# First attention: one projection for the queries and keys of a head group, position rows loaded from a table, transposes for the softmax sums

## The chip, the cores and the metric

The kernel runs on one core of a Trainium2 chip. The metric is the device time of one execution in microseconds. The engines are named TensorE (PE in the rows, PEld for its weight loads), VectorE (DVE), ScalarE (ACT), GpSimd (POOL) and SyncE (SP, which only issues DMAs here).

## The reference

Two transformer layers on x of shape [2, 1024, 256] in float32, each an attention and a mixture of experts, with a layer norm ahead of each:

```python
x = x + L0_attn(layernorm(x))     # 16 heads of 16, ALiBi, causal
x = x + L0_ffn(layernorm(x))      # 16 experts, top 2, and a shared one
x = x + L1_attn(layernorm(x))
x = x + L1_ffn(layernorm(x))
```

The change is in the first attention:

```python
q, k, v = heads(x @ wq + bq), heads(x @ wk + bk), heads(x @ wv + bv)
scores = q @ k.T / sqrt(16) + slope[h] * (j - i)    # masked where j > i
out = softmax(scores) @ v @ wo + bo
```

## The kernel before

The first attention works in 8 steps: 4 groups of 4 heads, and for each group the two batches of 1024 tokens. `step(n, ...)` computes the scores, probabilities and outputs of step n and, woven into them, projects and prepares the queries and keys of step n + 1. Ahead of step 0 a front does the layer norm, the projection for step 0, the values V of all heads, and the row maxima of step 0. Steps 1 to 6 are three passes of a loop over two steps; step 7 prepares nothing, and a last part (kind "end") finishes the second half of step 7's outputs.

A head takes 32 rows in a projection: 16 for its dimensions, then 5 for the positions, then zeros. The position rows carry the ALiBi bias through the product of queries and keys: such rows as -a*t in the queries against 1 in the keys, with the slope split into a high part a and a low part b. A group's queries and keys need two projections (side 0 and 1), each in two chunks of 512 tokens: P0 to P3. For each, TensorE (L1374; L1397 in the front) fills the PSUM bank psX; VectorE's `with_positions` (L908) writes tq = psX + coefficient * position; ScalarE's `high_part` (L681) adds the bias and rounds to float32r into QKs; VectorE's `low_part` (L914) takes the remainder. SP's `stack` (L406 to L414) then copies the high and low parts, 32 rows per head, into the four 32-row quarters of QS (high, high, low, low) and KS (high, low, high, low) of the step's parity, so that one float32r matmul over 128 rows gives the product of both parts. That is 32 copies of 128 KB a step: it waits for both chunks of queries, copies QS for heads 0 and 1, waits for both chunks of keys, copies KS for heads 0 and 1, and then heads 2 and 3.

`max_scores` (L1293, in banks 4 and 5, 36 pieces a step, 9 per head, from slot 7 on) computes the scores once for their row maxima, which VectorE takes (L921). `turn` transposes the maxima, `negate` (L932 to L937) negates and splits them, and SP's `neg_rows` (L420) writes them into row 20 of the first and third quarter of QS. Then `scores` (L1313), exp on ScalarE (L673) and `values` (L1329) run in 24 slots. Column 16 of each head in VS is 1, so row 16 of a head's 32 output rows is the softmax sum.

psX is shared by everything that is woven in; `X_AT` gives the slots, and `x_ready` and `x_used` are counted through in the order of `ORDERS`:

```python
X_AT = {-1: "P0", 0: "P1", 1: "P2", 2: "P3", 3: "S1", 5: "B1", 7: "W1a",
        9: "W1b", 13: "S0", 15: "B0", 17: "W0a", 19: "W0b"}
```

S (`sums`, L1338) moves the sum rows of the output oT into 16 columns by matmuls against the matrix `spread`; VectorE takes reciprocals (L942) and repeats them 32 times (rb, L944); B (`spread_out`, L1345) turns them back by matmuls against the identity; VectorE multiplies (L949); W (`out_rows`, L1353) multiplies by wo and VectorE adds to X (L955). S1, B1, W1a and W1b belong to the second half of the queries of the step before; they are absent in step 0. S0, B0, W0a and W0b belong to the step's own first half.

In the front VectorE adds the biases into the coefficients (L862, L863) behind the layer norm. GpSimd adds bo to all of X (L537) and then copies a group's values into VS before each step (`stage`, L545); in the loop that waits for the last values matmuls of the step before, because it writes the buffer that they read. In the first attention GpSimd issues no DMA.

## Time and profile before

| | us |
|---|---|
| median of 3 runs | 1884.2 |
| lowest and highest run | 1876.94, 1887.46 |
| profiled execution | 1882.54 |
| its span | 1880.5 |
| granted TensorE clock, mean | 0.95 |
| TensorE matmul busy | 1688.7 (90%) |
| VectorE busy | 1044.9 (56%) |
| ScalarE busy | 743.2 (40%) |
| GpSimd busy | 573.1 (30%) |

The times of rows are microseconds from the start of the span. A matmul of float32 shows as two instructions; their ends are modelled, so that neighbours overlap in the rows, and the distance from start to start is the better measure. The granted clock is a share of 2.4 GHz: 0.5 is the level of 1.2 GHz.

### The profile page before, as it was taken

The numbers are of one execution on the slowest core, as the hardware profiler recorded it, in microseconds if no ns is written. First come the engines' busy times: TensorE is split into PE (matmuls) and PEld (weight loads), VectorE is DVE, ScalarE is ACT, GpSimd is POOL, SyncE is SP. The second block draws the span as 40 slices with busy tenths as digits, with TensorE's granted clock in tenths as the row PEclk, the third lists the DMA queues.
The fourth block names the chain that finished last, engine by engine and source line by source line (L and its number), as shares of the span: only waits on it lengthen the run. The fifth ranks groups of instructions, "written<-read, shape, count | busy, mean of one in ns | idle before, by whom it ended". The sixth has DMA issues, their size and how long they took to land.

```text
span 1880.5 us, 30102 instructions
## 1 busy us (share of the span) xinstructions
PE 1688.7 (90%) x9328; PEld 1135.1 (60%) x9329; DVE 1044.9 (56%) x2121; ACT 743.2 (40%) x1628; POOL 573.1 (30%) x568
## 2 busy tenths in 40 slices
PE   3888889888988899876999998999899999689998
PEld 2544545454547766643666666676676667477666
DVE  7645565556616533465666665666566665464335
ACT  1033334433342133223555554555455555122332
POOL 2000000000000167406454544454445441003771
PEclk9789999999986999987999999999999999779999
DMA  3343134421308023420111121111010110441335
GB/s 110 84 97 84 35 70 89 96 64 34 88 1 253 17 93 97 128 77 0 37 12 18 13 36 14 18 13 36 14 18 12 36 15 12 132 130 46 97 98 162
DMA packets 96774, 117.01 MB, mean 62 GB/s; under 512 B 51534, under 2 KB 78288, under 8 KB 95664
## 3 DMA queue, kind: packets, MB, share of 16 engines
q1 hardware_dynamic: 87440, 90.34, 20.3%
q0 software_dynamic: 9216, 25.18, 4.4%
q8 instruction: 64, 1.05, 0.3%
q14 instruction: 54, 0.44, 0.3%
HBM read 62.65 MB, written 19.01 MB: 43 GB/s over the span
## 4 chain that ended last, share of the span: by engine, by line
PE 64%; DVE 11%; DMA 11%; issue 7%; POOL 3%; SPq 2%; ACT 1%; DVEq 0%; POOLq 0%; ACTq 0%
PE PS L1472 10%; PE PS L1508 7%; DMA rows<-rc 7%; PE PS L1620 6%; PE PS L1645 5%; PE PS L1632 4%; PE PS L1575 4%; PE PS L1293 4%; DVE MXP L921 3%; PE PS L1329 3%; PE PS L1313 3%; PE PS L1595 3%; PE PS L1374 2%; PE PS L1495 2%; PE PS L1353 2%
## 5 line engine op out<-in xcount | busy, mean ns | idle before, releaser
L1173 DVE TENSOR_REDUCE mneg<-PS 128x1 f32<-128x128 f32 (+7 forms) x256 | 192.8, 754 | 220.4 <-PE PS L1623 217.9
L784 ACT ACTIVATE P<-PS,mneg 128x128 f32<-128x128 f32 (+7 forms) x256 | 189.9, 742 | 143.4 <-DVE mneg L1173 140.9
L673 ACT ACTIVATE PT<-PS 128x1024 f32<-128x1024 f32 (+1 forms) x192 | 153.7, 808 | 222.6 <-PE PS L1317 133.4
L921 DVE TENSOR_REDUCE MXP<-PS 128x4 f32<-128x512 f32 x288 | 188.8, 687 | 42.2 <-PE PS L1295 40.5
L1632 PE MATMUL PS<-ident,P 128*128 128x128 f32 x1152 | 179.5, 280 | 14.3 <-ACT P L784 7.0
L563 POOL DMA_INDIRECT xs<-xrows,src_row x96 | 93.2, 971 | 309.3 <-DVE wS L1113 259.4
L1293 PE MATMUL PS<-KS,QS 128*128 128x512 f32 (+3 forms) x384 | 154.4, 457 | 30.1 <-DVE MXP L921 17.7
L1620 PE MATMUL PS<-KH,QH 128*128 128x512 f32 (+3 forms) x384 | 155.0, 458 | 20.6 <-issue 10.2
L720 ACT ACTIVATE sg<-PS 128x176 f32<-128x176 f32 x160 | 50.8, 318 | 299.0 <-PE PS L1472 297.3
L1508 PE MATMUL PS<-W,hT 88*128 (+1 forms) x640 | 168.7, 387 | 0.0
L792 ACT ACTIVATE PT<-PS 128x512 f32<-128x512 f32 (+1 forms) x192 | 104.5, 544 | 107.4 <-PE PS L1632 105.0
L1645 PE MATMUL PS<-PT,CA 128*64 128x256 f32 (+1 forms) x1280 | 143.3, 367 | 1.4 <-DVE PT L1180 0.8
L1632 PEld LDWEIGHTS PS<-ident,P 128*128 128x128 f32 x1152 | 124.5, 142 | 31.1 <-issue 11.3
L1472 PE MATMUL PS<-W,xTs 128*128 x384 | 135.1, 474 | 5.7 <-issue 5.7
L599 POOL TENSOR_TENSOR F<-r,rope 128x512 f32<-128x512 f32 x80 | 110.9, 1386 | 87.6 <-ACT r L770 85.7
L1022 DVE TENSOR_TENSOR hb<-sg,PS 128x176 f32<-128x176 f32 x160 | 53.9, 337 | 150.3 <-ACT sg L720 88.0
L545 POOL COPY VS<-V 128x64 f32 (+1 forms) x64 | 12.7, 251 | 408.6 <-PE PS L1329 382.6
L602 POOL TENSOR_TENSOR F<-F,r 128x512 f32<-128x512 f32 x80 | 103.5, 1294 | 96.9 <-DVE r L1166 95.1
L1313 PE MATMUL PS<-QS,KS 128*128 128x512 f32 (+2 forms) x384 | 119.9, 399 | 13.0 <-DMA QS<-mh 12.8
L1575 PE MATMUL PS<-XT,WQ 128*128 128x512 f32 x256 | 129.3, 629 | 2.5 <-ACT r L770 2.5
L1293 PEld LDWEIGHTS PS<-KS,QS 128*128 128x128 f32 x384 | 78.9, 207 | 74.8 <-DVE MXP L921 59.4
L1508 PEld LDWEIGHTS PS<-W,hT 88*128 88x128 f32 x640 | 111.8, 195 | 9.6
(170 smaller groups left out, 3124.9 us busy)
## 6 DMA issues: line engine op xcount, KB each, us to landing
W<-in_w_dram SPq DMA_DIRECT2D x6, 2816.0 KB
QS<-QKs SPq DMA_DIRECT2D x128, 128.0 KB, 2.4
KS<-QKs SPq DMA_DIRECT2D x128, 128.0 KB, 2.4
yg<-yrows SPq DMA_DIRECT2D x32, 256.0 KB, 4.9
NB<-rows SPq DMA_DIRECT2D x128, 64.0 KB, 3.4
xrows<-XN SPq DMA_DIRECT2D x2, 2048.0 KB, 29.1
wqn<-in_wqn_dram SPq DMA_DIRECT2D x5, 512.0 KB, 3.8
wog<-in_wog_dram SPq DMA_DIRECT2D x5, 512.0 KB, 4.4
```

Source lines behind the costliest of these rows:

```text
L673: nc.scalar.activation(PT[:, s % 4, :, lo:QC], PS[:, 2 * (s % 2):2 * (s % 2) + 2, lo:QC], ACT.Exp, scale=0.25).then_inc(a0["probs"], 1)
L784: nc.scalar.activation(P1[:, s % 4, 0:unit_width(s)], scored, ACT.Exp, bias=mneg1[:, s % 4:s % 4 + 1], accum_out=sum1[:, j % 2, 2 * h + i: ...
L921: nc.vector.reduce_max(MXP[:, h, 4 * u:4 * u + 4], PS[:, 4 + i % 2, :].rearrange("p (b k) -> p b k", k=P), AXX).then_inc(a0["max_taken"], 1)
L1173: nc.vector.reduce_max(mneg1[:, s % 4:s % 4 + 1], scored, AXX, negate=True).then_inc(a1["maxed"], 1)
L1293: last = nc.tensor.matmul(out, QS[:, par, h, qt * P:(qt + 1) * P], KS[:, par, h, k0 * P:(k0 + blocks) * P], start=True, stop=not diag)
L1313: last = nc.tensor.matmul(PS[:, bank, wide(lo):QC], KS[:, par, h, kt * P:(kt + 1) * P], QS[:, par, h, qc * QC + wide(lo):(qc + 1) * QC], s ...
L1472: last = nc.tensor.matmul(PS[:, b, 0:2 * HID], x[kc], w[kc], start=(kc == 0), stop=(kc == 1))
L1508: last = nc.tensor.matmul(PS[:, 6 + b, 0:D], hT[:, b, half, :], w[half], start=(half == 0), stop=(half == 1))
L1575: last = nc.tensor.matmul(bank, WQ[:, heads + "ab".index(use[1]), kc, :], XT[:, kc, lo:lo + QC], start=(kc == 0), stop=(kc == 1))
L1620: nc.tensor.matmul(PS[:, bank, at:at + width], q[:, p, h, queries], k[:, b, k0:k0 + width], start=start, stop=(q is QL and bank != parts[- ...
L1632: last = nc.tensor.transpose(PS[:, 4 + t % 2, k * P:(k + 1) * P], P1[:, u % 4, (k0 + k) * P:(k0 + k + 1) * P], ident[:])
L1645: last = nc.tensor.matmul(psO[64 * h:64 * h + 64, lo:2 * P], CA[:, b * TB + kt, :], PT1[:, j % 2, h, kt, lo:2 * P], start=(kt == 0), stop= ...
```

## The change

- wqk holds, per head, 16 columns of queries and 16 of keys, so that one projection gives both for a group. It has two chunks, P0 and P1, at slots -1 and 1. P2 and P3 are gone.
- ScalarE's `high_part` reads psX and adds the bias; VectorE's `low_part` reads psX too, and its end frees the bank. tq, `with_positions`, the table of positions and the coefficients are gone, with VectorE's two adds in the front.
- `stack` waits for the end of P1's low part. Its 32 copies have 16 rows (64 KB) each, and go head by head: four of QS, four of KS.
- The position rows (16 to 20 of each quarter) come from a new table c_rows in DRAM: for each group and side four DMAs of 5 rows by 4096 columns, issued on GpSimd's queue behind the staging of the same step (`positions`). Row 20 is zero in the table where the negated maxima come later. TensorE waits for them (`rows_in`) ahead of max score 0.
- The rows from 21 to 31 are no longer written by copies. ScalarE clears QS and KS of both parities ahead of the layer norm's copies, four instructions over 128 x 4096.
- S and B are transposes now; S turns all 32 rows of each head, and the reciprocal reads every 32nd column from column 16.

```diff
-        FRONT = ["P0", "P1", "P2", "P3"]
+        FRONT = ["P0", "P1"]
...
-        X_AT = {-1: "P0", 0: "P1", 1: "P2", 2: "P3", 3: "S1", 5: "B1", 7: "W1a", 9: "W1b", 13: "S0", 15: "B0", 17: "W0a", 19: "W0b"}
+        X_AT = {-1: "P0", 1: "P1", 3: "S1", 5: "B1", 7: "W1a", 9: "W1b", 13: "S0", 15: "B0", 17: "W0a", 19: "W0b"}
...
+            def stack(n, par, kind, at):
+
+                sp.wait_ge(a0["x_used"], x_index(at, "P1", kind) + 1)
+                for h in range(4):
+                    for side, dst, part in ((0, QS, (0, 0, 1, 1)), (1, KS, (0, 1, 0, 1))):
+                        src = QK[32 * h + 16 * side:32 * h + 16 * side + 16]
+                        for quarter in range(4):
+                            sp.dma_start(dst[32 * quarter:32 * quarter + 16, par, h, :].bitcast(F32), src[:, part[quarter], :].bitcast(F32)).then_inc(copied[par][h], 16)
...
-                sp.wait_ge(a0["x_ready"], x_index(2 * k + 2, "P3", 1) + 1)
                 sp.dma_start(wqk[:], A["wqk"][bass.ds(g, 1)].rearrange("a p b c -> p (a b) c")).then_inc(a0["w_in"], 16)
...
+            def positions(g, par):
+
+                for side, dst in ((0, QS), (1, KS)):
+                    for quarter in range(4):
+                        at = 8 * g + 4 * side + quarter
+                        src = A["c_rows"][at] if isinstance(g, int) else A["c_rows"][bass.ds(at, 1)].rearrange("a r n -> (a r) n")
+                        nc.gpsimd.dma_start(dst[32 * quarter + 16:32 * quarter + 21, par, :, :].rearrange("p h t -> p (h t)"), src.bitcast(F32R)).then_inc(rows_in[par], 16)
+
             nc.gpsimd.memset(VS[:], 0.0).then_inc(pool_ready, 1)
+            for par in range(2):
+                pool.wait_ge(cleared, 2 * par + 2)
+                positions(0, par)
...
                 stage(2 * k + 2, g, 0)
+                positions(g, 0)
...
                 stage(2 * k + 3, g, 1)
+                positions(g, 1)
...
+            act.wait_ge(ident_in, 16)
+            for par in range(2):
+                for stacked in (QS, KS):
+                    nc.scalar.activation(stacked[:, par].rearrange("p h t -> p (h t)"), ident[:, 0:1].to_broadcast([P, 4 * SEQ]), ACT.Copy, scale=0.0).then_inc(cleared, 1)
...
+            def high_part(n, c, par, kind, at):
+
+                act.wait_ge(a0["cg"], n + 1)
+                act.wait_ge(a0["x_ready"], x_index(at, f"P{c}", kind) + 1)
+                nc.scalar.activation(QK[:, 0, c * QC:(c + 1) * QC], psX, ACT.Identity, bias=cg[:, par, :]).then_inc(a0["hi_ready"], 1)
...
-                nc.vector.tensor_tensor(coef[:, :, 0], coef[:, :, 0], bqk[:, :, 0], ALU.add).then_inc(coef_ready, 1)
-                nc.vector.tensor_tensor(coef[:, :, 2], coef[:, :, 2], bqk[:, :, 1], ALU.add).then_inc(coef_ready, 1)
-                dve.wait_ge(coef_ready, 2)
...
+            def low_part(n, c, par, kind, at):
+
+                cols = slice(c * QC, (c + 1) * QC)
+                dve.wait_ge(a0["hi_ready"], 2 * n + c + 1)
+                nc.vector.scalar_tensor_tensor(QK[:, 1, cols], psX, cg[:, par, :], QK[:, 0, cols].bitcast(F32), ALU.add, ALU.subtract).then_inc(a0["x_used"], 1)
...
-                nc.vector.reciprocal(rc[:], psX[:, 0:16]).then_inc(a0["x_used"], 1)
+                nc.vector.reciprocal(rc[:], psX[:, 16:QC:32]).then_inc(a0["x_used"], 1)
...
                 if i % NB == 0:
                     pe.wait_ge(copied[par][i // NB], k_round)
+                if i == 0:
+                    pe.wait_ge(rows_in[par], k_round)
...
-                    last = nc.tensor.matmul(psX[:, 4 * t:4 * t + 4], oT[:, t * P:(t + 1) * P], spread[:, 0:P:32], start=True, stop=True)
+                    last = nc.tensor.transpose(psX[:, t * P:(t + 1) * P], oT[:, t * P:(t + 1) * P], ident[:])
...
-                    last = nc.tensor.matmul(psX[:, t * P:(t + 1) * P], rb[:, 4 * t:4 * t + 4, :].rearrange("p a b -> p (a b)"), ident[:], start=True, stop=True)
+                    last = nc.tensor.transpose(psX[:, t * P:(t + 1) * P], rb[:, 4 * t:4 * t + 4, :].rearrange("p a b -> p (a b)"), ident[:])
```

## Rows read from the trace of the kernel before

**Rows 1.** The first line of the page.

```profile
span 1880.5 us, 30102 instructions
```

**Rows 2.** Stretches: start:end and length, busy time (count) of each engine, clock, DMA.

```profile
62.55:95.60 33.05, 27.37 (x82) 15.15 (x82) 24.90 (x46) 0.00 (x0) 2.89 (x16) 0.60 0.15 33
...
281.56:341.50 59.94, 53.82 (x323) 30.09 (x322) 36.00 (x66) 23.00 (x30) 1.61 (x8) 1.00 0.32 71
...
563.00:1880.00 1317.00, 1211.54 (x6665) 864.89 (x6664) 721.25 (x1483) 553.80 (x1379) 549.36 (x497) 0.95 0.23 58
```

**Rows 3.** The chain of waits in one loop step: start, us, what.

```profile
281.56 1.79 PE PS L1374 x4
...
287.00 1.98 PE PS L1374 x4
...
290.46 1.00 PE PS L1338 x8
...
292.12 0.75 DVE QKs L914
...
294.07 0.59 SPq L414
...
294.71 2.39 DMA KS<-QKs
...
315.89 1.10 PE PS L1345 x8
```

**Rows 4.** The front in order of time: start, us, engine, line, idle before.

```profile
21.40 1.97 PE L1272 MATMUL PS<-ident,XN 128*128 128x128 f32 x8 [3.55 <-DVE XN L889]
...
27.68 8.87 POOL L537 TENSOR_TENSOR X<-X,bob 128x4096 f32<-128x4096 f32 x1 [24.86 <-DVE XN L889]
27.77 8.80 DVE L862 TENSOR_TENSOR coef<-coef,bqk 128x4 f32<-128x4 f32 x1
...
28.69 3.40 PE L1397 MATMUL PS<-XT,wqk 128*128 128x512 f32 x4
...
38.52 3.66 PE L1397 MATMUL PS<-XT,wqk 128*128 128x512 f32 x4 [6.44 <-DVE tq L908]
...
47.79 13.98 PE L1406 MATMUL PS<-wv,XT 128*128 128x256 f32 x64
...
62.55 0.50 PE L1293 MATMUL PS<-KS,QS 128*128 128x512 f32 x1 [0.78 <-DVE V L991]
```

**Rows 5.** TensorE in order of time: P0, scores 0, and max score 0 of two steps.

```profile
116.07 0.50 PE L1293 MATMUL PS<-KS,QS 128*128 128x512 f32 x1 [2.92 <-DMA KS<-QKs]
...
277.27 1.98 PE L1374 MATMUL PS<-XT,wqk 128*128 128x512 f32 x4 [0.37 <-DVE mneg L932]
...
280.71 0.73 PE L1313 MATMUL PS<-QS,KS 128*128 128x512 f32 x2 [1.45 <-DMA QS<-mh]
...
297.23 0.50 PE L1293 MATMUL PS<-KS,QS 128*128 128x512 f32 x1 [0.60 <-DMA KS<-QKs]
```

**Rows 6.** Groups by form, ScalarE's exp: count, busy us, mean ns, idle before.

```profile
L673 ACT ACTIVATE PT<-PS 128x1024 f32<-128x1024 f32 x96 | 97.7, 1023 | 127.9 <-PE PS L1313 88.8 <-PE PS L1317 39.1
...
L673 ACT ACTIVATE PT<-PS 128x512 f32<-128x512 f32 x32 | 18.2, 596 | 37.5 <-PE PS L1317 37.5
```

**Rows 7.** TensorE in order of time: transposes of the second attention.

```profile
1002.09 0.83 PE L1632 MATMUL PS<-ident,P 128*128 128x128 f32 x6
```

**Rows 8.** GpSimd in order of time; the page's row of the scatters' landing (us).

```profile
276.57 1.67 POOL L545 COPY VS<-V 128x64 f32 x8 [58.37 <-PE PS L1329]
...
641.28 0.95 POOL L563 DMA_INDIRECT xs<-xrows,src_row  x1 [0.30 <-issue]
...
yrows<-ys,dst_row POOLq DMA_INDIRECT x96, 2.4
```

**Rows 9.** Stretches of the front's row maxima and of the second attention.

```profile
69.00:80.00 11.00, 9.96 (x29) 5.62 (x30) 8.21 (x13) 0.00 (x0) 0.00 (x0) 0.51 0.00 0
...
1000.00:1012.00 12.00, 11.64 (x81) 8.52 (x79) 6.88 (x11) 7.23 (x15) 4.54 (x4) 1.00 0.29 34
```

More of the change, by code:

```diff
@@ L82, in tables @@
     masks[:, 1] = np.where(i[:, None] > i[None, :], MASKED, 0)
-    spread = np.zeros((P, P), np.float32)
-    for h in range(4):
-        spread[32 * h + 16, 32 * h:32 * h + 32] = 1
     before = (i[:, None] < i[None, :]).astype(np.float32)
@@ L98, in tables @@
     return {
-        "c_ident": np.eye(P, dtype=np.float32), "c_masks": masks, "c_spread": spread, "c_before": before,
-        "c_pos": t.reshape(1, SEQ), "c_coef": coef, "c_rope": rope, "c_small": small, "c_numbers": numbers,
+        "c_ident": np.eye(P, dtype=np.float32), "c_masks": masks, "c_before": before,
+        "c_rows": rows.reshape(32, 5, 4 * SEQ), "c_rope": rope, "c_small": small, "c_numbers": numbers,
     }
@@ L220, in build @@
         ph = Phase()
-        wqk = ph("wqk", [P, 4, P])
+        wqk = ph("wqk", [P, KC, P])
         wo0 = ph("wo0", [P, 4, D])
@@ L701, in step @@
                 evac(n, 1, kind)
-            for i in range(4):
+            for i in range(2):
                 high_part(0, i, 0, "front", 0)
@@ L982, in _ @@
             pick(0, 0, 0)
-            for i in range(4):
-                with_positions(0, i, 0, "front", 0)
-                low_part(0, i, 0)
+            for i in range(2):
+                low_part(0, i, 0, "front", 0)
             for i in range(NT // 2):
@@ L1391, in _ @@
             pe.wait_ge(a0["w_in"], 16)
-            for i in range(4):
-                side, c = i // 2, i % 2
+            for c in range(2):
                 pe.wait_ge(LN[0]["xt"], 2 * c + 2)
-                free_x(0, f"P{i}", "front")
+                free_x(0, f"P{c}", "front")
                 for kc in range(KC):
-                    last = nc.tensor.matmul(psX, wqk[:, 2 * side + kc, :], XT[:, kc, c * QC:(c + 1) * QC], start=(kc == 0), stop=(kc == 1))
+                    last = nc.tensor.matmul(psX, wqk[:, kc, :], XT[:, kc, c * QC:(c + 1) * QC], start=(kc == 0), stop=(kc == 1))
                 last.then_inc(a0["x_ready"], 1)
@@ L1739, in laid_out, with heads @@
 def laid_out(v):
[L1741 to L1744 removed]
+    def heads(q, k):
+        return np.stack([q.reshape(-1, 16, 16), k.reshape(-1, 16, 16)], 2).reshape(-1, 4, P)
     f = lambda name: np.asarray(v[name])
[L1746 to L1747 removed]
+    wqk = heads(f("L0_attn_wq"), f("L0_attn_wk")).reshape(KC, P, 4, P).transpose(2, 1, 0, 3)
     out = {
@@ L1750, in laid_out @@
         "wqk": np.pad(wqk, ((0, 1), (0, 0), (0, 0), (0, 0))),
-        "bqk": np.stack([heads(f("L0_attn_bq")[None])[:, 0], heads(f("L0_attn_bk")[None])[:, 0]], -1).transpose(1, 0, 2),
+        "bqk": heads(f("L0_attn_bq"), f("L0_attn_bk"))[0].T,
         "wv": f("L0_attn_wv"), "bv": f("L0_attn_bv")[None], "bo": f("L0_attn_bo")[None],
```

98 lines of the change are left out of this document (28 added, 70 removed).

## The prediction

> **What bounds the kernel now.** I read the page for the span [rows 1], then the stretches, their busy times and clock [rows 2], then the chain of waits of one step [rows 3] and the front in order of time [rows 4]. The change touches only the first attention, which ends near 563; the 1317 us behind it keep their code. One loop step is 59.9 us with TensorE busy for 53.8, VectorE 36.0, ScalarE 23.0, GpSimd 1.6, at a granted clock of 1.00. So TensorE's own order sets the step, and what counts is what it runs and the few places where it waits.
>
> The chain of one step has two halves. In the first, up to 297.2, it runs through the projections P1, P2, P3, each near 2.0 us, then values, sums, VectorE's reciprocal, the last low part, SP's issues of the KS copies and their landing: max score 0 starts at 297.23 after 0.60 us of idleness put down to that DMA [rows 5]. In the second half TensorE and the row maxima of VectorE take turns, and the chain passes through the sums (1.00) and the spread (1.10).
>
> In the front, P0 is through at 32.1, but VectorE sits 8.80 us in an add of 4 columns, beside GpSimd's 8.87 us add over X [rows 4]. P1 therefore starts at 38.52, the V projection at 47.79 and the first max score at 62.55.
>
> **The change, part by part.** I count in the time of the step that starts at 281.5.
>
> Projections: of four only P0 and P1 stay. P0 lies under the wait for the negated rows, as now. P1 goes behind scores 1. P2 and P3 leave TensorE: 2.00 + 1.98 = 4.0 us from the chain [rows 3].
>
> Evacuation: VectorE's add of positions goes. ScalarE now reads PSUM itself, about 0.60 by its exps of 512 columns [rows 6], and VectorE's low part, 0.75 [rows 3], frees the bank after that. psX is thus held 1.4 us for a projection, about twice as long as for the one add. Behind it stand scores 2, 3 and values 0 on TensorE, in other banks; the next user, the sums, comes 2.5 us later. I cost it at nothing; without that cover it would be 0.7 a step, 5 in all. ScalarE gets P1's high part between exp 1 and exp 2, with 23 of 60 us busy.
>
> Copies: P1, at 281.56 now [rows 3], comes some 0.7 later, behind scores 1: through at 284.0, high part at 284.7, low part at 285.5. SP then sends head 0's eight copies (four QS, four KS) 0.63 apart (0.59 and 0.04 between [rows 3]): the eighth is out at 285.5 + 7 x 0.63 + 0.59 = 290.5 and lands 2.39 later, 292.9, so max score 0 starts at 293.05. TensorE itself would be there by 296.63 - 4.0 - 1.0 (sums and spread, below) = 291.6: it waits 1.4 us, for the copies. The gain in the first half is 297.23 - 293.05 = 4.2 us. Each copy has half the partitions; if it lands in 2.0, it is 4.6. The next heads follow 5 us apart, while TensorE takes some 10 a head. Step 0 waits 2.92 us there today [rows 5], for the same copies, and I give it 4.2 as well. Steps 0 to 6 project for the next one: 7 x 4.2 = 29.4 us. The wqk load is issued behind the stack on SP, half as large, and wanted a step later; the negated rows come 30 us after both: nothing.
>
> Sums and spread: eight half-matmuls each today, 1.00 and 1.10 us [rows 3]. Transposes of the same shape stand as 6 in 0.83 us [rows 7], so 4 take 0.56: 0.44 and 0.54 saved, 0.98 a pair. There are 16 pairs. The six of the loop's first half, ahead of max score 0, go into its new wait and give nothing. The other ten (S0/B0 in eight steps, S1/B1 of step 7 and of the end) are on the chain, 9.8 us; VectorE's maxima take part of it back, and I take 8 (bounds 0 and 10).
>
> GpSimd's position rows: eight DMAs of 80 KB per step that the trace does not have. The nearest rows are its gathers, 0.95 busy and 0.30 between them, with a landing of 2.4 for the scatters [rows 8]. They queue behind the staging copies, done at 276.57 + 1.67 = 278.25. Then 278.25 + 8 x 1.25 + 2.4 = 290.7, under the 293.05 at which max score 0 starts: 2.4 us of cover. The wait pays from 1.5 us per DMA. From below, with 5 rows instead of 128, an issue could be half a gather; from above nothing in the trace bounds a DMA into 5 partitions which also converts to float32r, so I carry 2.5 us as the end that costs: a stall of about 7.6 us in six loop steps. I take the gather's price, the only GpSimd DMA here. Nothing else is behind it on GpSimd until the next staging.
>
> On that DMA the Trainium skill speaks (DMA: Bandwidth & Descriptors, SWDGE vs HWDGE vs iDMA): a float32r destination always casts, which only GpSimd's queue can do. Its section on why a DMA increments its semaphore by 16 has the number of DMA engines from the slowest dimension, so that 5 rows would go to 5 of the 16. Both speak for rival A; neither gives a time, and by them alone the sum stays. No row here shows a casting DMA or one of 5 rows.
>
> Front: the coefficient adds go. VectorE's clears and the pick end near 29, P0 at 28.69 + 3.40 = 32.1, high and low part at 33.5, P1 in 3.66, the time it took with the clock low [rows 4], at 37.2, where V starts instead of at 47.79: 10.6 us, of which I keep 10.5. Head 0's copies start at 38.7 and have landed by 46.1, before V ends at about 52. The row maxima of the front keep their 33 us [rows 2]. ScalarE's four clears of 4096 columns: (1023 - 596) / 512 = 0.83 ns a column, 3.6 us each [rows 6], 14.6 us from 3 to about 18. The layer norm's first copies wait behind them, but TensorE has four banks and needs a freed one only at its fifth pair, 21.4 [rows 4]; ScalarE then has caught up. They would have to end 2.6 us later to cost anything. GpSimd's sixteen first DMAs (from 10.5 on, some 20 us) push its add over X to about 31 to 40. Bounds: if P1 is already at the full clock, +1.7; if that add blocks VectorE's low parts too, V starts only near 44.4 and 3.4 of the 10.5 stay.
>
> The Trainium skill has a rule for it (SBUF — State Buffer, Who interferes with whom): VectorE blocks beside a GpSimd instruction that reads SBUF if it has two SBUF inputs, and not with at most one, outside the two-port modes. The 8.80 us row agrees. By the rule the low part, with one input in PSUM, runs on, and the whole 10.5 holds.
>
> **Sum:** 10.5 + 29.4 + 8 = 47.9 us. The profiled execution took 1882.5 (span 1880.5 and 2.0 around it), 1.7 under the median of the three runs. It would become 1834.6, and 1884.2 - 47.9 = 1836.3: I say 1836.
>
> **Rivals.**
> A, the position rows come too late. For: new DMAs on a queue whose engine issues slowly, converting, wanted 15 us after they may start, with 2.4 us to spare. Against: the gathers' price. At 2.0 us a DMA they land at 296.7, a stall of 3.6 us in six steps, 22 us: 1858. At 2.5 the gain is gone but for 2: 1882. It decides from 2.75 us a DMA, 5.6 + 4.0 = 9.6 us a step, 1894; 3.2 us give 1915, slower. The same end comes if the rows move slowly instead, landing 14 us after the last issue rather than 2.4.
> B, the front keeps its delay, since GpSimd's add, now later, lies over VectorE's low parts: 1836 + 7 = 1843.
> C, the clock. In the front's maxima it stood at 0.51 [rows 9], the 1.2 GHz level, with TensorE at work but stopping at every maximum. The change adds an idle stretch of 1.4 us to each step and takes dense matmuls out. If the clock fell once a step, P0 alone would cost 3.7 [rows 4] instead of 2.0, and a stretch of some 8 us perhaps 3 more: 7 x 3 = 21, so 1857. Against it: the steps wait 1.45 us for the negated rows now [rows 5] and stay at 1.00.
> D, the transposes are no faster than what they replace: 1844. The Trainium skill would have this (TensorE: Matmul & The Clock Gate, Part 4: PE-mode transpose): transposes do not hold the clock up as matmuls do. The second attention speaks against it: the stretch around its transposes [rows 7] stands at 1.00 [rows 9].
>
> **Chances.** Forecast 0.58 (its own range 1822 to 1846), A 0.20, B 0.09, C 0.07, D 0.06. The measurement tells about 0.5% from no change, 9.4 us. Of A, 0.09 lies beyond 1893.6 and 0.04 between 1874.8 and 1893.6; with a little of C, slower is 0.10, same 0.06, faster 0.84. The range has 1822 below (landing 2.0, P1 and some of the maxima at full clock) and 1866 above, through A at 2.15 us a DMA, B, C and D.
>
> **What the profile after would show.** Two projections a step; max score 0 some 15.8 us behind the start of P0 (277.27 to 297.23 now, 20.0) and waiting for DMA KS, not for rows from the table; step near 54.9 us; GpSimd's issues 1.25 apart; transposes 0.56 for four; V starting near 37 and the first max score near 52. I am wrong if TensorE waits at max score 0 for the position rows, if the sums and spreads leave the second half as long as it is, or if clock 0.5 appears inside the steps.

## The result and the profile after

The changed kernel takes 1875.8 us (median of 20 runs, 1861.7 to 1884.0) against 1883.5 for the kernel before on the same chip: 0.9956 of it, 95% interval 0.9935 to 0.9978. The forecast was 1836, with a range of 1822 to 1866. Of the 48 us that the sum promised, 8 came. The profiled execution, 1884.0 us, is the slowest of the 20; the stages below are read from it.

Its span is 1881.7 us, against [rows 1]. One loop step and two short stretches in it (columns as in [rows 2]; a step is counted from one issue of the negated rows to the next), and the sum over the six steps:

```profile
202.40:267.10 64.70, 52.80 (x299) 29.25 (x298) 31.89 (x60) 21.58 (x28) 5.61 (x17) 0.89 0.28 46
206.00:210.00 4.00, 0.00 (x0) 0.00 (x0) 0.00 (x0) 0.00 (x0) 0.66 (x2) 0.71 0.38 50
210.00:214.00 4.00, 3.99 (x10) 2.19 (x11) 0.00 (x0) 2.05 (x2) 0.00 (x0) 0.50 0.30 45
...
sum 376.30, PE 304.51 PEld 167.87 DVE 191.30 ACT 129.47 POOL 32.78; mean PE 50.75 PEld 27.98 DVE 31.88 ACT 21.58 POOL 5.46
```

Against [rows 2], TensorE has 3 us less work in a step and the step is longer: 376.3 / 6 = 62.7 us instead of 59.9, where 54.9 was forecast. For 4 us no engine but GpSimd does anything. TensorE's clock falls within this wait and is still at 0.50, the 1.2 GHz level, for the first 4 us of its work behind it. The work in the same step, in order of time:

```profile
201.01 1.61 POOL L545 COPY VS<-V 128x64 f32 x8 [56.12 <-PE PS L1317]
...
201.74 1.99 PE L1361 MATMUL PS<-XT,wqk 128*128 128x512 f32 x4 [0.37 <-DVE mneg L923]
...
202.37 1.15 SPq L410 DMA_DIRECT2D QS<-mh  x2
202.57 2.05 POOL L526 DMA_DIRECT2D QS<-in_c_rows_dram  x4
...
204.61 2.05 POOL L526 DMA_DIRECT2D KS<-in_c_rows_dram  x4
...
210.01 1.21 PE L1301 MATMUL PS<-QS,KS 128*128 128x512 f32 x2 [6.29 <-DMA QS<-mh]
...
224.96 0.79 PE L1281 MATMUL PS<-KS,QS 128*128 128x512 f32 x1 [2.40 <-DMA KS<-QK]
```

Line 1301 is the scores (1313 before), 1361 the projection, 1281 the maxima. GpSimd issues its eight position transfers 0.2 us after SyncE has begun to issue the two negated rows. Scores 0, which waited 1.45 us for those rows in [rows 5], waits 6.29. The chain has the transfer itself:

```profile
202.37 0.52 SPq L410
202.89 0.04 issue
202.93 6.96 DMA QS<-mh
209.89 0.12 issue
210.01 1.21 PE PS L1301 x2
```

It is the second of the two that is late: the first lands in 2.1 us, as both did before. In the six loop steps it takes 4.8, 7.0, 7.0, 8.1, 8.6 and 7.9 us; in step 7, beside which GpSimd sends nothing, 2.2. Over the first attention the waits of TensorE, in all, their number and the longest:

```profile
PE PS L1301 <- DMA QS<-mh: 43.0, 7, 7.9
```

against 12.8 in 7 before. The front did what was forecast and a little more (line 1383 is its projection, 1392 the V projection, 686 the high part, 906 the low part):

```profile
27.79 8.88 POOL L537 TENSOR_TENSOR X<-X,bob 128x4096 f32<-128x4096 f32 x1 [6.18 <-DVE XN L890]
...
32.29 0.75 DVE L906 SCALAR_TENSOR_TENSOR QK<-PS,cg,QK 128x512 fp32r<-128x512 f32 x1 [3.51 <-ACT QK L686]
33.19 1.96 PE L1383 MATMUL PS<-XT,wqk 128*128 128x512 f32 x4 [1.80 <-DVE QK L906]
34.98 13.98 PE L1392 MATMUL PS<-wv,XT 128*128 128x256 f32 x64
...
49.74 0.50 PE L1281 MATMUL PS<-KS,QS 128*128 128x512 f32 x1 [0.78 <-DVE V L977]
```

V starts at 34.98 instead of 47.79 [rows 4]. So the front gives 12.8 us, the six steps cost 6 x 2.8 = 17, and step 0 (56.2 us instead of 61.8) and the part from step 7 on (43.8 instead of 46.4) give 8.

### The profile page after: what moved, and what is told of

Same layout as the page of the kernel before. It is cut to its first block, busy times and chain, and to the rows that moved or that the text cites. A ratio compares the mean times of both kernels' runs of the same rounds, so it can differ in the third digit from the quotient of the medians.

```text
span 1881.7 us, 29722 instructions
## 1 busy us (share of the span) xinstructions
PE 1663.2 (88%) x9136; PEld 1121.0 (60%) x9137; DVE 1001.9 (53%) x2071; ACT 745.6 (40%) x1616; POOL 604.1 (32%) x632
## 4 chain that ended last, share of the span: by engine, by line
PE 62%; DMA 14%; DVE 10%; issue 6%; SPq 4%; POOL 3%; ACT 1%; DVEq 0%; POOLq 0%; ACTq 0%
PE PS L1458 10%; DMA rows<-rc 8%; PE PS L1494 7%; PE PS L1606 6%; PE PS L1631 5%; PE PS L1618 4%; PE PS L1281 4%; PE PS L1561 4%; PE PS L1301 3%; DVE MXP L912 3%; PE PS L1317 3%; DMA QS<-mh 2%; PE PS L1581 2%; PE PS L1481 2%; SPq L404 2%
## 5 line engine op out<-in xcount | busy, mean ns | idle before, releaser
L1281 PE MATMUL PS<-KS,QS 128*128 128x512 f32 (+3 forms) x384 | 158.6, 469 | 37.9 <-DVE MXP L912 18.1
L601 POOL TENSOR_TENSOR F<-r,rope 128x512 f32<-128x512 f32 x80 | 110.4, 1380 | 85.5 <-ACT r L775 83.7
L1281 PEld LDWEIGHTS PS<-KS,QS 128*128 128x128 f32 x384 | 81.2, 213 | 82.6 <-DVE MXP L912 59.2
```

Source lines behind the costliest of these rows:

```text
L1281: last = nc.tensor.matmul(out, QS[:, par, h, qt * P:(qt + 1) * P], KS[:, par, h, k0 * P:(k0 + blocks) * P], start=True, stop=not diag)
```

## The experiments

The kernel before did not take the same time beside all of them. Beside variants 5 to 8 and 13 to 15 the kernel before took 1955 us, beside the others 1878 to 1884. In the profiles of those variants the extra time lies behind the first attention, mostly in the second attention's normalising rows (17 to 31% of the chain is there, 8% in the changed kernel's profile). So a ratio holds only against the kernel before of the same set, and I compare steps: the mean distance of the six issues of negated rows in the loop, from each profile. Before it is 59.9, after 62.7.

**1. No position transfers in the loop.** All groups use group 0's rows.

```diff
                 stage(2 * k + 2, g, 0)
-                positions(g, 0)
```

> The changed kernel without the position DMAs of the three loop passes (48 of the 64): the rows of the first group stay, so the bias is that of group 0 for all heads. Theory 1, the position rows take DMA engines that the negated rows need: the negated rows land in 2.2 us again instead of 5 to 8, the clock stays at 1.00 in the steps, a step takes some 55 us, and the time is 40 us under the changed kernel, near 1836, ratio 0.975 to the kernel before. Rival, the copies of 16 rows or the longer hold of psX cost the time: the steps stay near 62 us and the ratio at 0.99 to 1.00.

0.9713 (0.9670 to 0.9757), 1831.8 us; steps 54.7. TensorE in order of time in one step, the one with the longest wait for the keys' copies (1299 is the scores, 1359 the projection, 1324 and 1331 sums and spread, 1279 the maxima):

```profile
192.61 1.98 PE L1359 MATMUL PS<-XT,wqk 128*128 128x512 f32 x4 [0.37 <-DVE mneg L921]
196.09 0.72 PE L1299 MATMUL PS<-QS,KS 128*128 128x512 f32 x2 [1.49 <-DMA QS<-mh]
...
201.28 0.66 PE L1324 MATMUL PS<-ident,oT 128*128 128x128 f32 x4
...
203.43 0.66 PE L1331 MATMUL PS<-ident,rb 128*128 128x128 f32 x4
...
208.97 0.49 PE L1279 MATMUL PS<-KS,QS 128*128 128x512 f32 x1 [2.47 <-DMA KS<-QK]
```

The transfers cost the whole missing gain, 8.0 us a step: 5.0 of it is the longer wait for the negated rows (39.3 us in six steps against 1.5 each), 0.4 a longer one for the keys' copies (11.4 in six against 8.8). The rest comes with TensorE at 0.50.

**2. The same eight transfers added to the kernel before**, into memory that is free there, beside its own position adds.

```diff
                 stage(2 * k + 2, g, 0)
+                positions(g)    # same eight, into XN
```

> The kernel before, with the position DMAs added in the loop at the same place (behind the staging), the same 8 of 5 rows and 80 KB a step, converting, into the memory of the layer norm, where nobody reads them. Theory 1: the negated rows land 3 to 6 us later in six steps, and the clock falls behind the wait: 30 to 45 us slower, ratio 1.016 to 1.024. If the lateness of the negated rows comes from another part of the change: 1.000.

1.0176 (1.0137 to 1.0215); steps 65.5 instead of 59.9, negated rows in 6.9 and then 4.8 to 5.3 us. So it is the transfers, whatever the rest of the change.

**3. The transfers after scores 0.**

```diff
-                pool.wait_ge(a0["pv"], 24 * (2 * k + 1))
+                pool.wait_ge(a0["scores"], 24 * (2 * k + 1) + 1)
```

> All of the changed kernel, but GpSimd starts the staging and the position DMAs of a step only when scores 0 of the step are done, so after the negated rows have landed. Theory 1: negated rows 2.2 us again; the position rows, 1.7 + 4.1 us of GpSimd and some 7 us of landing behind scores 0, end about 13 us later, while max score 0 stands some 11.6 us behind scores 0, so a new wait of 1 to 3 us a step at max score 0; ratio 0.975 to 0.985. If the DMAs cost time by being on the queue at all, whenever they run, the ratio stays near 0.995.

1.0156 (1.0114 to 1.0197), slower than the kernel before: I had expected a gain. The negated rows land in 2.15 us again, but now the transfers lie over the stacks' copies:

```profile
213.22 0.73 PE L1301 MATMUL PS<-QS,KS 128*128 128x512 f32 x2 [1.39 <-DMA QS<-mh]
...
237.52 0.79 PE L1281 MATMUL PS<-KS,QS 128*128 128x512 f32 x1 [13.87 <-DMA KS<-QK]
```

Steps 68.7. Of the copies sent beside them some land in 2.8 us and some only in 14.5. In both places, then, what SyncE's queue sends beside these transfers is late.

**4. The transposes alone, in the kernel before.**

```diff
-    nc.tensor.matmul(psX[:, 4 * t:4 * t + 4], oT[...], spread[:, 0:P:32], ...)
+    nc.tensor.transpose(psX[:, t * P:(t + 1) * P], oT[...], ident[:])
```

> The kernel before with the transposes for sums and spread alone. By the terms of the sum: four transposes in 0.56 us instead of 1.00 and 1.10, ten to sixteen pairs on the chain, 8 to 14 us, 1870 to 1876, ratio 0.992 to 0.996. If they bring nothing, 1.000.

0.9986 (0.9960 to 1.0012): no difference that the times show, and 8 us less would be 0.9958, just outside. Steps 59.5. The wait for the keys' copies grows from 6.5 to 12.1 us in 7, 0.9 a step, which takes the first half's share. The second half's stays where the clock does: four steps at 1.00 last 59.0 to 59.1 us instead of 59.9, two at 0.97 last 60.5 (a step before, one of the four, one of the two):

```profile
217.95:277.81 59.86, 53.72 (x323) 30.00 (x321) 35.88 (x66) 22.98 (x30) 1.49 (x8) 1.00 0.34 76
...
220.41:279.46 59.05, 51.91 (x307) 28.16 (x306) 36.02 (x66) 22.98 (x30) 1.61 (x9) 1.00 0.34 77
279.46:339.96 60.50, 53.31 (x307) 28.96 (x306) 36.10 (x67) 22.98 (x30) 1.61 (x9) 0.97 0.32 70
```

**5. Is it the conversion?** The table is rounded once, the loop copies plain bits from it.

```diff
+    nc.gpsimd.dma_start(rowsR, A["c_rows"].bitcast(F32R))    # once, at the start
-    src = A["c_rows"][...]
+    src = rowsR[...]                                         # both sides bitcast(F32)
```

> The changed kernel with the table rounded once, at the start, by one transfer of GpSimd's queue into a second table in DRAM of TensorE's operand type; the 64 transfers of the position rows then copy plain bits out of it, in the same place, number, shape and queue. Nothing of the computation is left out. Theory 1a, the conversion on the way is what makes each of them slow (the profile of the changed kernel shows some 10 GB/s for each of five or six DMA engines at work): the eight are in within 5 us instead of 10 to 13, the negated rows land in under 4 us instead of 5 to 8.6, and the time is 0.976 to 0.986 of the kernel before. Theory 1b, the shape is (five destination rows, so five engines carry 640 KB, at a rate that the conversion does not set): landings of 5 to 8.6 us stay and the time is 0.992 to 1.000 of the kernel before. The front pays for the rounding transfer in both; it runs under the transfers of x and the layer norm, so I expect at most 2 us from that.

1.004 (1.0002 to 1.0078), and negated rows in 5.0 to 7.6 us, steps 62.4. No. The front loses 19.5 us here (first negated rows at 103.2 instead of 83.7), since all waits for the rounding; I had expected 2.

**6. Is it the fallen clock?** Idle matmuls inside the wait.

```diff
                     if s == 0 and kind == 1:
+                        for i in range(11):
+                            nc.tensor.matmul(PS[:, 4, :], wqk[:, 0, :], XT[:, 0, 0:QC], ...)
```

> The changed kernel, and on TensorE 11 matmuls of 128x512 whose result nobody reads, into a bank that is free there, between the first projection P0 and the wait for the negated rows in steps 1 to 6 (4.7 us at full clock, inside a wait of 5 to 8.6 us). Nothing of the computation is left out. If the fall of the granted clock to 0.50 after that wait (206 to 214 us and 222 to 232 us of the profile) costs time of its own, the first stretch of matmuls after it runs at full clock: matmuls of some 8 us at half clock become 4, so up to 3 us in each of six steps, and the time is 0.982 to 0.990 of the kernel before. If what follows is bound by VectorE's maxima and the landing alone, the clock is better in the profile and the time is within 0.3 per cent of the changed kernel's: 0.993 to 0.998.

1.0012 (0.9985 to 1.0039). Each came out as two instructions, 9.6 us and not 4.7, so scores 0 starts 2.7 us later than after the plain wait, and the steps are still only 62.9. Three of them have a clock of 1.00 over the whole step and last 61.9; the other three 0.97, and last 63.3 to 64.5. Such a fall costs 1.4 to 2.6 us.

**7. Is it the bytes?** The rows that no group changes stay; 256 KB instead of 640.

```diff
-                positions(g, 0)
+                positions(g, 0, (0, 3), (3, 4))    # queries rows 0 to 2, keys row 3
```

> The changed kernel with the table's rows in another order, so that those that differ from one group of heads to the next lie together: three of five on the queries' side, one of five on the keys' side. A step's eight transfers then carry 256 KB instead of 640 KB, in the same place and queue; the rows of ones and of position numbers are set once for each buffer. Nothing of the computation is left out. Theory 1 (the transfers' packets keep engines busy that the negated rows need) says: in flight 4 to 7 us instead of 10 to 13, so part of the overlap goes: negated rows in 3.5 to 6 us instead of 5 to 8.6, and the time is 0.980 to 0.989 of the kernel before. The rival, that it is the number of transfers (eight of 16 packets and their issue) that delays the others, says the same landings as now and 0.994 to 0.998.

0.9984 (0.9952 to 1.0017), negated rows in 5.2 to 7.3 us, steps 61.7: at 40% of the bytes the delay is nearly whole. The packets say more. Eight microseconds of this kernel, the DMA queues:

```profile
DMA packets 323, 0.28 MB, mean 36 GB/s; under 512 B 205, under 2 KB 311, under 8 KB 311
```

Twelve packets have 8 KB or more: the queries' 4 x 3 rows, each row of 16 KB one packet. The keys' single rows have none: they go in short ones.

**8. The same, issued when the negated rows have landed.**

```diff
+                pool.wait_ge(a0["row1"], 32 * (k + 1))
                 stage(2 * k + 2, g, 0)
```

> As the kernel with fewer rows, and GpSimd issues them only when the negated rows of the step that runs have landed (a wait for their semaphore ahead of its staging copies). Nothing of the computation is left out. Between that landing and the copies of the stacks for the next step lie some 9 to 13 us in the profiles of the variants without collision, and 256 KB at the rate seen need 5 to 7 us. Theory 1 says: negated rows land in 2.2 us, the stack copies are as fast as without the position transfers (the wait of TensorE for KS some 12 us in 7 steps), steps of 54 to 56 us, and the time is 0.972 to 0.979 of the kernel before, near the 0.971 of the variant without the transfers. If the cost were not the overlap but the work itself (conversion, engines, memory), moving it would leave it: 0.982 to 0.990.

0.9916 (0.9886 to 0.9946), steps 59.2: the best of the three places tried for GpSimd's multi-row transfers, not the 54 to 56 expected. The wait for the keys' copies is 28.6 us in 7 steps instead of some 12.

**9. A shorter filling** (five calls, ten instructions).

> The changed kernel with idle matmuls in the wait as in the filled variant before, which turned out to be 22 of 0.44 us (9.6 us, 2.7 us beyond the landing); here 10 of them, 4.4 us at full clock, so that they end before the negated rows land. Nothing of the computation is left out. In the long variant the steps were as long as the changed kernel's (62.9 against 62.7 us) though the maxima of P0's half began 2.7 us later: so the fall of the clock costs about 3 us a step. Theory: with the short filling steps are 59.5 to 60.5 us, TensorE's clock in the first stretch after the landing is 1.00, and the time is 14 to 18 us below the changed kernel's own (0.985 to 0.990 of the kernel before where the changed one stands at 0.996). Rival: the clock costs nothing, because VectorE or the landing of KS sets the pace: steps stay at 62 to 63 us.

0.9942 (0.9913 to 0.9971), steps 61.6, where 59.5 to 60.5 was expected. The landings ran up to 8.8 us here, so up to 3.9 us of wait stayed and the clock was 0.95 to 0.97. The one step in which the wait was nearly filled (0.3 us left) lasted 59.7, as expected. The ratio can't be told from the changed kernel's 0.9956; with 1 and 6 the clock's part in the changed kernel is 1 to 3 us a step.

**10. Four transfers**, the queries' alone; the keys' rows of the later groups are left out.

> The changed kernel with the queries' four transfers alone in the loop; the keys' position rows stay those of the first group for every group, which is left out of the computation. So four transfers of 80 KB (320 KB) in place of eight (640 KB), while the variant with fewer rows had eight of 16 or 48 KB (256 KB) and the same landings of 7 us. Theory by number (each transfer of GpSimd's queue takes its time on the engines whatever its size): the negated rows land in 4 to 5 us, steps of 59 to 60 us. Theory by bytes is already in doubt; it would say the same landings as in the variant with fewer rows, 6.6 to 7.3 us, or at most as long as 320 KB need at 50 GB/s, 6.4 us.

0.9968 (0.9940 to 0.9997), negated rows in 4.8 to 8.6 us, steps 62.8: no less than with eight. But the slice of half a microsecond in which one packet of 16 KB starts shows how long it holds its engine (share of 16 engines):

```profile
DMA packets 1, 0.02 MB, mean 33 GB/s; under 512 B 0, under 2 KB 0, under 8 KB 0
...
q0 software_dynamic: 1, 0.02, 29.7%
```

0.297 x 16 x 0.5 = 2.4 us for this packet.

**11. Variant 5 with the eight plain transfers on SyncE's queue, behind the negated rows.**

```diff
             def positions(g, par):
...
+                sp.dma_start(dst[...], src.bitcast(F32)).then_inc(copied[par][0], 16)
```

> The variant with the table rounded once, and in the loop the same eight plain transfers, of the same five rows each, issued by SyncE's queue right behind the negated rows instead of by GpSimd's beside them; GpSimd keeps the first two sets. Nothing of the computation is left out. SyncE is idle there for some 8 to 13 us before it issues the stack copies (32 issues); eight more at some 0.6 us are 5 us. Theory 1 says: the negated rows land in 2.2 us (they are ahead in the same queue), the stack copies begin where they begin now, and the steps are 54.5 to 57 us, the time 0.972 to 0.982 of the kernel before. Rival 1c: the five-row shape makes them slow in any queue, their packets are still in flight when the copies begin, and TensorE waits for KS instead (more than 5 us a step): steps of 59 to 62 us.

1.0067 (1.0041 to 1.0093). Negated rows 2.1 us, but TensorE waits 55.8 us in 7 at max score 0; steps 63.4. So it is not GpSimd's queue, as the rival said. The semaphore of this wait counts head 0's copies and here the position rows too, so the profile doesn't say which of them were the late ones.

**12. The same with the rows that differ.**

> As the variant before it, and only the rows that differ between groups (three and one of five, 256 KB a step). Nothing of the computation is left out. If bytes or rows hold the engines in SyncE's queue, this is 1 to 4 us a step faster than the variant with all five rows; if the number of transfers does, or nothing, the two are equal within 0.3 per cent. Steps of 54.5 to 57 us, 0.972 to 0.980 of the kernel before.

0.9794 (0.9744 to 0.9843), steps 55.0 and 11.4 us of that wait in 7, with 17 us still lost in the front (101.2). At the same eight transfers this is 8.4 us a step less, more than the 1 to 4 expected: in SyncE's queue the number of rows or bytes does matter.

**13. The table in pieces of 1 KB** (a gap of one number behind every 256).

> The changed kernel with one thing altered, the table in DRAM: behind every 256 numbers of a row lies one unused number, so that a transfer can't move a row of 16 KB as one piece and moves 16 pieces of 1 KB. Same eight transfers a step, same 640 KB, same five rows, same conversion, same queue and moment. Nothing of the computation is left out. Theory 1d (new): each row of 16 KB goes as one packet of one DMA engine, which holds that engine some 2 us (in the variant with four transfers, one 16 KB packet in half a microsecond shows a busy share of 0.33 of 16 engines, 2.6 us); rows of successive transfers queue on the same few engines, four deep, and the second of the negated rows, which needs its piece from every engine, waits for four of them, 8 us. In short pieces spread over all engines the same bytes hold none for long: no packets of 8 KB or more in the step, negated rows in 2.2 to 4 us, steps of 55 to 58 us, 0.972 to 0.985 of the kernel before. Rival: it is GpSimd's queue itself (its descriptors, or the number of packets, which grows here from 5 to 80 in each transfer) that delays the other: landings of 7 us or more, steps of 62 us or more, 0.995 to 1.01.

0.9937 (0.9904 to 0.9970), no packet over 2 KB, and negated rows in 7.2 to 8.4 us, steps 61.9. Short packets alone don't help; but as the expectation of 16 says, the pieces kept the engines busier than the whole rows do.

**14. Each row a transfer of its own**, 16 a step.

(The code here is abridged.)

```diff
-    for side, quarter:           dma(dst[32 * quarter + 16 + r0:32 * quarter + 16 + r1], ...)
+    for side, quarter, row:      dma(dst[32 * quarter + 16 + row:32 * quarter + 17 + row], ...)
```

> The variant with fewer rows (256 KB a step by GpSimd's queue beside the negated rows), and each row a transfer of its own: 16 transfers a step of 16 KB in place of eight of 48 or 16 KB. Nothing of the computation is left out. The profile of that variant shows single-row transfers as 16 packets of 1 KB, three-row ones as three packets of 16 KB. Theory 1d: no packet of 16 KB is left, so the negated rows land in 2.2 to 4 us and steps are 54.5 to 57 us, 0.970 to 0.980 of the kernel before. If the number of transfers of GpSimd's queue were what delays, this is worse than eight: 8 us and more, steps of 62 to 65 us.

0.9776 (0.9721 to 0.9831). The same 256 KB as in 7, from the same queue at the same moment, in twice the transfers (the page of queues and issues of 8 us; KB each, median us to landing):

```profile
DMA packets 608, 0.30 MB, mean 37 GB/s; under 512 B 288, under 2 KB 608, under 8 KB 608
...
QS<-in_c_rows_dram POOLq DMA_DIRECT2D x11, 16.0 KB, 2.8
KS<-in_c_rows_dram POOLq DMA_DIRECT2D x4, 16.0 KB, 2.6
```

Scores 0 then, and max score 0:

```profile
202.15 0.73 PE L1302 MATMUL PS<-QS,KS 128*128 128x512 f32 x2 [1.85 <-DMA QS<-mh]
...
216.17 0.49 PE L1282 MATMUL PS<-KS,QS 128*128 128x512 f32 x1 [1.89 <-DMA KS<-QK]
```

Negated rows in 2.5 to 2.9 us, steps 56.8, 2.1 more than without the transfers. So it is the several rows in one transfer: from GpSimd's queue a transfer of one row goes in packets of 1 KB, one of several rows sends each row whole, and the latter holds the other queue back for longer. This run changes two more things, though: the length of the packets, and how fast the bytes are issued (16 KB with each issue of 0.5 us instead of 48). What tells them apart is how many packets are late.

A negated row is 48 packets, 32 of 512 B and 16 shorter ones, so three for each of sixteen engines if they share it evenly. q1 is SyncE's queue. The packets of the second row in three kernels, those that start within half a microsecond of its first one, and then the late ones, up to its landing. Changed kernel, five rows a transfer, the half microsecond from 204.1 and the rest:

```profile
q1 hardware_dynamic: 33, 0.01, 11.0%
...
q1 hardware_dynamic: 15, 0.01, 2.3%
```

Variant 7, three rows a transfer, the half microsecond from 200.5 and the rest:

```profile
q1 hardware_dynamic: 39, 0.01, 12.0%
...
q1 hardware_dynamic: 9, 0.00, 4.6%
```

And this variant, one row a transfer, 0.6 us from 200.8, with nothing of that queue behind it:

```profile
q1 hardware_dynamic: 48, 0.02, 12.8%
```

Late are 15 of 48 with five rows, 9 with three and none with one: three packets for each row of a transfer. These counts are the same in all six loop steps of each, and 15 in each step of variants 2, 5, 6, 9, 10 and 18.

**15. Variant 12 with the rounding behind the first two sets of rows.**

```diff
+    pool.wait_ge(rows_in[par], 128)                          # both sets are in
+    nc.gpsimd.dma_start(rowsR, A["c_rows"].bitcast(F32R))
```

> The best variant so far (fewer rows, plain, by SyncE's queue behind the negated rows), with the rounding of the table moved behind the first two sets of rows, so that the front no longer waits for it: there it cost 17 us (first negated rows at 101.2 us against 83.7). Nothing of the computation is left out. I expect that to come back in full: steps of 55 us as before, and a time of 0.968 to 0.974 of the kernel before, at or a little under the 0.971 of the variant without any loop transfers.

0.9727 (0.9677 to 0.9776), steps 54.8, the front back but for 5 us (first negated rows at 88.7). Two of its steps have a clock of 0.97 and last 55.6 and 56.1, the other four 1.00 and 54.1 to 54.2.

**16. Pieces of 4 KB at even addresses.**

> The variant with short pieces turned out to hold the engines longer for the same bytes (80 pieces of 1 KB in each transfer, at odd addresses: the eight kept the engines busy for over 8 us at a share above 0.9), so it could not tell the packet's length from the load. Here the table has a gap of 4 KB behind every 4 KB, so a row goes as four pieces of 4 KB at even addresses: 20 pieces a transfer, same bytes, number, conversion and queue as in the changed kernel. Nothing of the computation is left out. Theory 1d (a row of 16 KB on one engine, four deep): the pieces spread over the engines, the longest stay on one is two pieces, negated rows land in 2.5 to 5 us, steps of 55 to 60 us, 0.975 to 0.988 of the kernel before. Rival 1e: each piece is read and written apart, so the engines carry more work than with whole rows, and landings stay at 5 to 8 us: 0.99 to 1.00.

0.9934 (0.9908 to 0.9960), negated rows in 6.7 to 7.5 us, steps 62.1: rival 1e. With 13 this says that short packets alone are no cure. The transfers still have five rows as their outer dimension, and the late packets of the second negated row are again 15 in four of six steps of 13 (17 in two) and in three of six here; in the other three they are 27 to 30, twice as many.

**17. Variant 15 with two idle matmuls before the wait for the keys' copies.**

```diff
+    if i == 0 and not isinstance(k_round, int):
+        pe.wait_ge(a0["max_taken"], MAXES * n - 1)
+        for _ in range(2):
+            nc.tensor.matmul(PS[:, 4, :], XT[:, 0, 0:P], XT[:, 0, 0:QC], start=True, stop=True)
```

> The best variant so far (fewer rows, plain, by SyncE's queue, table rounded behind the first sets), and two idle matmuls of 128x512 (four instructions, 1.7 us at full clock) before TensorE's wait for the keys' stack copies in steps 1 to 6. Nothing of the computation is left out. Of the steps of that variant most last 54.2 us and a few 55 to 57.6, and those have TensorE's clock at 0.50 for some 6 us after that wait of 1.6 to 3.1 us. If a wait filled with work keeps the clock, all steps last 54.2 us and the time is 2 to 8 us less: 0.967 to 0.972 of the kernel before. If the filling only pushes the maxima back, steps of 55 to 56 us, 0.972 to 0.976.

0.9695 (0.9661 to 0.9729), 1825.3 us, 53 under the kernel before of the same chip: the fastest. Two of its steps:

```profile
145.80:200.20 54.40, 49.41 (x303) 27.29 (x302) 31.85 (x61) 21.47 (x28) 1.58 (x9) 1.00 0.27 45
200.20:255.20 55.00, 49.74 (x303) 27.33 (x302) 31.85 (x60) 21.47 (x28) 1.65 (x9) 1.00 0.27 47
```

Steps 54.5 on the mean, none with a fallen clock. The difference to variant 15 is within the two intervals.

**18. Two transfers of five rows;** the other position rows of the later groups are left out.

> The changed kernel with two of the queries' four transfers in the loop and none of the keys'; the other position rows stay those of the first group for every group, which is left out of the computation. Same five rows of 16 KB in a transfer, so at most two long packets, not four, stand on any engine ahead of the second of the negated rows. Theory 1d (engine time queued ahead of it on the fullest engine, some 1.2 to 2 us for each long packet): it lands in 3.5 to 5 us instead of 7 to 8, steps of 56 to 59 us, 0.978 to 0.990 of the kernel before. Rival: any transfer of several rows in GpSimd's queue holds the other back for a fixed time: landings of 7 us again, steps of 62 us, 0.995 to 0.999.

0.9909 (0.9884 to 0.9935), negated rows in 6.2 to 6.5 us, steps 62.2. I had expected 3.5 to 5. The delay is 4.1 us with two such transfers, 2.7 to 6.4 with four, and no more with eight. Of the second row's 48 packets 33 go at once; these are the last two of the 15 late ones:

```profile
DMA packets 2, 0.00 MB, mean 2 GB/s; under 512 B 1, under 2 KB 2, under 8 KB 2
...
q1 hardware_dynamic: 2, 0.00, 3.7%
```

(the quarter microsecond from 208.5; the row was issued at 203.4 and its first packets went at 204.7).

## Why the prediction was wrong

**What held.** Steps without the position transfers last 54.7 us (54.9 forecast). In five of the six, max score 0 comes 15.1 to 15.3 us behind P0 (15.8), TensorE waits 1.2 to 1.3 us for the keys' copies (1.4) and SyncE's eight issues take 5.0 us (5.1). The step shown in experiment 1 is the sixth, with 16.4, 2.5 and 6.3. The front gave 12.8 instead of 10.5, mostly because P1 ran at the full clock, the bound that was named (+1.7). Rival B is false: GpSimd's add over X lies from 27.79 to 36.67 and the low part inside it takes 0.75 us.

On B the Trainium skill (SBUF — State Buffer, Who interferes with whom) had VectorE go on where one of its inputs lies in PSUM. The trace agrees with it.

**Sums and spread.** Four transposes take 0.66 us, not 0.56. Alone in the old kernel they make a step at the full clock 0.9 us shorter (0.98 forecast for a pair), and the first half's pair goes into the wait for the copies, as forecast. Two of the six steps had a fallen clock there and gave it back. The times of the whole kernel show no gain, so the 8 us are borne out by the steps alone. Rival D, that transposes are no faster, is false for the steps; for the time it stays open.

**The step that failed** is GpSimd's position rows, "2.4 us of cover", costed at nothing. It failed in two ways. The one that cost the time is the neighbour. What I did not do is ask what else is in flight while they are. I asked it of the other neighbour, the wqk load and the stacks ("the negated rows come 30 us after both: nothing"), and not of the transfers which GpSimd issues at the same moment as SyncE issues the negated rows. Both wait for the end of the same values. In the kernel before TensorE already waits 1.45 us for these rows [rows 5], so each microsecond on their landing is on the path: 5.0 us a step, 30 in six. Experiments 1 and 2 show this from both sides.

The other is the price of the transfers themselves. Their issue is cheaper than I took, 2.05 us for four, 0.51 each instead of 1.25. But the last of the eight lands 11.0 to 13.9 us after its issue ends, where I had 2.4 (the stretch from 206.2 to 206.6):

```profile
KS<-in_c_rows_dram POOLq DMA_DIRECT2D x1, 80.0 KB, 13.2
```

That is 15.4 to 17.9 us behind the staging, and in experiment 1 max score 0 starts 14.3 to 15.5 us behind it. In the changed kernel it starts 20 to 23 us behind it, held up by the negated rows, and so never waits for the position rows. Rival A, rows that "move slowly", did not come true as put, but by these landings the cover was 1 to 4 us short rather than 2.4 in hand; an estimate, as no run has the slow rows without the late neighbour.

**Rival C**, the clock, came with it, though hardly from the wait of 1.4 us that I named: in variant 1, where that wait is the only new one, the clock fell in one step of six. In the step shown the clock falls to 0.50 within the wait of 6.3 us, and the first 4 us of matmuls run at that level; behind max score 0's wait of 2.4 us it is at 0.50 again:

```profile
225.00:231.00 6.00, 6.00 (x24) 3.73 (x24) 3.35 (x5) 1.48 (x2) 0.00 (x0) 0.50 0.63 104
```

Of the 8.0 us a step 2.6 are left when the two waits' 5.0 and 0.4 are taken off; the filled variants have the clock at 1 to 3.

**The mechanism.** By the counts of late packets, a transfer of several rows from GpSimd's queue holds as many engines as it has rows, and a packet of 16 KB held one for 2.4 us. The negated row, in 48 short packets over all engines, is in only when the last of them is through: 33 go at once, and the 15 that stand on the five engines wait. With three rows it is 9. One-row transfers of the same bytes hold none back and leave the landing at 2.5 to 2.9 us. Variants 13 and 16, with short pieces but five rows outside, still have 15 or more late packets, and landings of 6.7 to 8.4 us.

The Trainium skill (DMA: Bandwidth & Descriptors, Why a DMA increments its semaphore by 16) has the number of engines from the slowest dimension: five rows, five engines, and a single row that is split in sixteen takes all. I had cited it for rival A alone. The counts of late packets agree, three for each row. No view here names the single engines; that the late packets are those of the same engines is read from the counts. The same page (Issuing engines are not separate DMA queues) has both queues run on the same sixteen; the changed kernel agrees, where transfers of GpSimd's queue make rows of SyncE's queue late.

**Open.** Why two transfers of five rows delay by 4.1 us and four or eight by hardly more. In all of them only 15 packets are late, so the second negated row meets the engines of one transfer, the one issued before it, however many follow; what sets the time that they wait is not shown. Nor is why it lands 1.6 to 2.5 us after the end of its last recorded packet in the changed kernel, against 0.7 where none is late. And in variant 8, 256 KB issued by GpSimd behind the negated rows still make TensorE wait 28.6 us for the copies, where variant 12, with the same rows from SyncE's queue, has 11.4. The times fit a simple reason: in one step of each, GpSimd stages its values first and issues from 4.4 to 9.0 us behind the first negated row, into the copies, which begin at 7.7; SyncE issues from 1.3 to 4.0 us behind it. No run has both queues issue at the same moment.

## What to carry to other kernels

When a transfer is added, list what other queues have in flight from its issue to its landing, and for each of those whether an engine waits for it already; the cover of the new transfer itself says nothing of them. A transfer into a few partitions with long rows is the one to look for: give it one row at a time, which worked here, or place it where nothing urgent follows. Don't take its landing from transfers of another shape: 2.4 us became 13. And before moving it, see what stands at the new place: here a move by 5 us was worse than the collision.

## What the runs showed of the hardware

- A direct transfer of GpSimd's queue takes it 0.51 us to issue, half a gather's 0.95 [rows 8].
- Of the 48 packets of a small transfer of SyncE's queue, 15 are late beside a five-row transfer of GpSimd's queue, 9 beside a three-row one, none beside single rows (changed kernel, variants 7 and 14, six steps each).
- The conversion to float32r costs the transfer nothing that can be seen (variant 5).
- From GpSimd's queue a row of 16 KB goes as one packet if the transfer has three or five rows, and as packets of 1 KB if it has one (variants 7 and 14).
- In the kernel before the clock stood at 1.00 in all six loop steps, with a wait of 1.4 to 1.6 us in each. In the changed kernel it fell to 0.50 within or right behind each of the six waits of 4 to 8 us, and in single steps of other variants also around shorter ones at max score 0: 1.3 and 2.1 us (variant 15), 1.5 us (two of six steps of variant 4), 1.2 us (variant 1).
